# The last group of every attention layer in another written-out order, on four engines

**Profiler page.** One profiled execution on the slowest core, in us unless ns is written; L12 is line 12 of the kernel. 1 busy time (PEld: TensorE's weight loads), 2 busy tenths in 40 slices (PEclk: granted clock), 3 DMA queues, 4 the chain that ended last, 5 costly groups with the idle time before them and its releaser, 6 DMA issues.

```text
span 1899.6 us, 27518 instructions
## 1 busy us (share of the span) xinstructions
PE 1809.1 (95%) x8840; PEld 1454.7 (77%) x8840; DVE 1254.5 (66%) x2202; ACT 833.3 (44%) x2410; POOL 971.8 (51%) x808
## 2 busy tenths in 40 slices
PE   5999999789888999999999999899999999999998
PEld 3777878667466888888888877778888888888777
DVE  6565555396687666666666668876666666666585
ACT  4455555362423444444443545134444444444441
POOL 2122222137256565665665664465656746756542
PEclk9999999899689999999999999899999999999999
DMA  5000010002111011110110101111101101101001
GB/s 187 16 23 26 22 27 15 17 4 96 34 40 31 26 44 33 33 44 17 50 39 17 55 17 46 37 28 29 44 28 39 39 17 55 35 20 55 17 18 45
DMA packets 37140, 69.46 MB, mean 37 GB/s; under 512 B 4394, under 2 KB 6186, under 8 KB 36946
## 3 DMA queue, kind: packets, MB, share of 16 engines
q1 hardware_dynamic: 37074, 68.61, 12.3%
HBM read 66.50 MB, written 2.10 MB: 36 GB/s over the span
## 4 chain that ended last, share of the span: by engine, by line
PE 62%; DVE 4%; POOL 2%; issue 2%; ACT 0%; POOLq 0%; DVEq 0%
PE ps L357 19%; PE ps L359 18%; PE ps L358 18%; PE ps L544 3%; PE ps L563 3%; PE ps L506 1%; POOL rope_a L2362 1%; DVE xn L1095 0%; DVE rope_b L1166 0%; DVE rope_b L1165 0%; DVE ot_lo L1201 0%; POOL rstd L2326 0%; POOL wo_loL L2334 0%; DVE rope_a L1164 0%; PE ps L476 0%
## 5 line engine op out<-in xcount | busy, mean ns | idle before, releaser
L2380 POOL TENSOR_TENSOR probs<-probs,rsums 128x512 f32<-128x512 f32 (+1 forms) x160 | 194.8, 1218 | 325.7 <-DVE rsums L1191 325.7
L2362 POOL TENSOR_TENSOR rope_a<-rope_a,rope_b 128x512 f32<-128x512 f32 x160 | 206.9, 1293 | 170.0 <-DVE rope_b L1166 170.0
L357 PE MATMUL ps<-wo_hiL,ot_hi 128*128 128x512 f32 x608 | 249.4, 410 | 8.9 <-DVE ot_lo L1206 4.6
L357 PE MATMUL ps<-xt_hi,wq_hiL 128*128 128x512 f32 x608 | 243.3, 400 | 1.7 <-DVE xt_lo L1102 1.5
L359 PE MATMUL ps<-wo_hiL,ot_lo 128*128 128x512 f32 x608 | 240.7, 396 | 0.0
L358 PE MATMUL ps<-wo_loL,ot_hi 128*128 128x512 f32 x608 | 240.6, 396 | 0.0
L359 PE MATMUL ps<-xt_hi,wq_loL 128*128 128x512 f32 x608 | 238.8, 393 | 0.0
L358 PE MATMUL ps<-xt_lo,wq_hiL 128*128 128x512 f32 x608 | 238.0, 392 | 0.0
L1877 ACT ACTIVATE probs<-ps,negmax 128x128 f32<-128x128 f32 x512 | 182.0, 372 | 90.7 <-DVE negmax L1173 90.4
L1894 ACT CAST ot_hi<-ps 128x512 fp32r<-128x512 f32 (+1 forms) x160 | 90.7, 567 | 274.6 <-PE ps L359 274.2
L2374 POOL TENSOR_TENSOR q_loL<-rope_a,q_hiL 128x512 fp32r<-128x512 f32 x128 | 164.4, 1295 | 29.5 <-ACT q_hiL L1864 29.5
(11 more groups left out here) (221 smaller groups left out, 4387.0 us busy)
## 6 DMA issues: line engine op xcount, KB each, us to landing
raw<-in_L_proj SPq DMA_DIRECT2D x108, 256.0 KB, 2.6
raw<-in_L_out SPq DMA_DIRECT2D x76, 256.0 KB, 2.6
raw<-in_F_w SPq DMA_DIRECT2D x16, 256.0 KB, 2.7
x<-in_x SPq DMA_DIRECT2D x8, 256.0 KB, 4.4
ct_raw<-in_ctx_t SPq DMA_DIRECT2D x4, 512.0 KB, 6.6
cn_raw<-in_ctx SPq DMA_DIRECT2D x8, 256.0 KB, 8.3
out<-x SPq DMA_DIRECT2D x8, 256.0 KB, 2.0
raw<-in_L_kv SPq DMA_DIRECT2D x8, 192.0 KB, 2.5
```

Source lines behind the costliest of these rows:

```text
L357: pe.matmul(dst, l_hi, r_hi, start=start, stop=False)
L2362: gp.tensor_tensor(rope_a[:, a], rope_a[:, a], rope_b[:], ALU.add).then_inc(L.s_rsum, 1)
L2380: gp.tensor_tensor(pv, pv, rsums[:, b % 2].unsqueeze(2).to_broadcast([P, GH, L.keys]), ALU.mult).then_inc(L.s_p, 1)
```

**Old kernel.**

- median of 3 runs: 1903.8 us (1902.8 to 1908.13)
- profiled execution, its own time: 1901.7 us
- its span in the trace: 1899.6 us
- PE busy: 1809.1 us, 95% of the span
- DVE busy: 1254.5 us, 66%
- POOL busy: 971.8 us, 51%
- ACT busy: 833.3 us, 44%
- chain that ended last: PE 62%, DVE 4%, POOL 2%, issue 2%

**Reference program.**

```python
x = x + tanh(g_xattn[0]) * L0_xattn(layernorm(x), ctx)      # 16 heads of 96, keys: context and latents
x = x + tanh(g_ffn[0])   * L0_ffn(layernorm(x))             # linear + mixture of low-rank experts
...
x = x + tanh(g_xattn[2]) * L2_xattn(layernorm(x), ctx, ctx, pos, mask)   # 32 heads of 128, rotary
x = x + tanh(g_ffn[2])   * L2_ffn(layernorm(x))
x = x + tanh(g_xattn[3]) * L3_xattn(layernorm(x), ctx, ctx)              # 32 heads of 128, rotary, causal
x = x + tanh(g_ffn[3])   * L3_ffn(layernorm(x))

def L2_xattn(query, key, value, ...):
    q = (query @ Wq).reshape(nb, S, 32, 128); k = (key @ Wk)...; v = (value @ Wv)...
    q = q * cos + rotate_half(q) * sin;       k = k * cos + rotate_half(k) * sin
    attn = softmax(where(mask == 0, -1e9, q @ k.T / sqrt(128)))
    return (attn @ v).reshape(nb, S, 32 * 128) @ Wo
```

**Modification.** The same operations are issued, in another order on each engine. In both last groups PE now begins with `scores(0)`, and the fillers that stood in one row at its head stand between the first batches; the lists of DVE, ACT and POOL are reordered to match. In layer 0 ACT takes the exponentials of batch 0 ahead of the projection tiles, and tile (0, 0) ahead of tile (0, 1). Nothing outside the last groups is changed.

```diff
                 def packed_last(i):                    # PE, layer 0
+                    scores(0, i)
                     fillers(0, i, only=0)
                     fillers(0, i, only=1)
+                    scores(1, i)
                     fillers(1, i, only=0)
+                    transposes(0, i)
                     fillers(1, i, only=1)
+                    heads_out(0, i)
                     fillers(2, i, only=0)
-                    scores(0, i)
-                    scores(1, i)
-                    transposes(0, i)
-                    fillers(2, i, only=1)
-                    heads_out(0, i)
                     scores(2, i)
                     transposes(1, i)
+                    fillers(2, i, only=1)
                     out_proj(0, i)
...
                 def last_group(i):                     # PE, layers 2 and 3
+                    scores(0, i)
+                    keys_queries(1, i)
                     fillers(0, i, only=0)
+                    scores(1, i)
+                    keys_queries(2, i)
                     fillers(0, i, only=1)
+                    keys_queries(3, i)
+                    transposes(0, i)
+                    scores(2, i)
                     fillers(1, i, only=0)
                     fillers(1, i, only=1)
-                    keys_queries(1, i)
+                    transposes(1, i)
+                    heads_out(0, i)
                     fillers(2, i, only=0)
-                    scores(0, i)
-                    scores(1, i)
-                    keys_queries(2, i)
-                    scores(2, i)
-                    keys_queries(3, i)
-                    transposes(0, i)
                     scores(3, i)
-                    heads_out(0, i)
-                    transposes(1, i)
                     out_proj(0, i)
...
                 def packed_last(i):                    # DVE, layer 0
+                    row_max(0, i)
+                    row_sum(0, i)
                     evacuate(0, 0, i)
-                    evacuate(1, 0, i)
-                    row_max(0, i)
-                    evacuate(1, 1, i)
-                    row_sum(0, i)
                     row_max(1, i)
                     pt_tail(0, i)
+                    evacuate(1, 0, i)
                     row_sum(1, i)
+                    evacuate(1, 1, i)
                     ot_tail(0, i)
...
                 def packed_last(i):                    # ACT, layer 0
                     head(7, 1, i, BEFORE)
+                    exps(0, i)
+                    head(0, 0, i)
                     head(0, 1, i)
+                    pt_head(0, i)
+                    head(1, 0, i)
                     wo_head(0, i)
-                    head(0, 0, i)
+                    wo_head(1, i)
+                    exps(1, i)
                     head(1, 1, i)
...
```

More of the change, by code:

```diff
@@ L657, in packed_last @@
                     out_proj(1, i)
-                    fillers(2, i, only=2)
                     heads_out(2, i)
                     scores(4, i)
+                    fillers(2, i, only=2)
                     transposes(3, i)
@@ L668, in packed_last @@
                     norm_transpose(after, 0)
+                    transposes(4, i)
                     out_proj(3, i)
@@ L673, in packed_last @@
                     out_proj(4, i)
+                    norm_transpose(after, 1)
                     heads_out(5, i)
-                    norm_transpose(after, 1)
                     scores(7, i)
@@ L678, in packed_last @@
                     out_proj(5, i)
+                    heads_out(6, i)
+                    transposes(7, i)
                     norm_transpose(after, 2)
-                    heads_out(6, i)
+                    out_proj(6, i)
                     norm_transpose(after, 3)
-                    transposes(7, i)
+                    norm_transpose(after, 4)
                     gates(0, 0)
-                    out_proj(6, i)
                     heads_out(7, i)
-                    norm_transpose(after, 4)
                     gates(0, 1)
@@ L782, in last_group @@
                     norm_transpose(after, 0)
+                    scores(6, i)
                     out_proj(3, i)
                     heads_out(4, i)
+                    scores(7, i)
+                    transposes(5, i)
                     norm_transpose(after, 1)
-                    transposes(5, i)
-                    scores(7, i)
                     out_proj(4, i)
                     heads_out(5, i)
-                    norm_transpose(after, 2)
                     transposes(6, i)
@@ L793, in last_group @@
                     heads_out(6, i)
+                    norm_transpose(after, 2)
                     transposes(7, i)
                     gates(int(phase[1]), 0)
+                    out_proj(6, i)
                     norm_transpose(after, 3)
-                    gates(int(phase[1]), 1)
-                    out_proj(6, i)
                     heads_out(7, i)
                     norm_transpose(after, 4)
+                    gates(int(phase[1]), 1)
                     gates(int(phase[1]), 2)
@@ L1298, in packed_last @@
                     pt_tail(3, i)
+                    residual(2, i)
                     norm_rows(after, 0)
+                    row_sum(4, i)
                     evacuate(2, 2, i)
-                    row_sum(4, i)
-                    residual(2, i)
-                    next_stats(1, i)
+                    next_stats(2, i)
                     ot_tail(3, i)
@@ L1306, in packed_last @@
                     pt_tail(4, i)
-                    next_stats(2, i)
+                    residual(3, i)
                     row_sum(5, i)
-                    residual(3, i)
                     norm_rows(after, 1)
-                    norm_tail(after, 0)
                     ot_tail(4, i)
@@ L1318, in packed_last @@
                     norm_rows(after, 2)
-                    norm_rows(after, 3)
                     ot_tail(5, i)
@@ L1322, in packed_last @@
                     pt_tail(6, i)
-                    norm_tail(after, 1)
+                    norm_tail(after, 0)
                     row_sum(7, i)
@@ L1326, in packed_last @@
                     next_stats(4, i)
+                    ot_tail(6, i)
+                    norm_rows(after, 3)
+                    norm_tail(after, 1)
+                    norm_rows(after, 4)
                     norm_tail(after, 2)
-                    ot_tail(6, i)
-                    norm_rows(after, 4)
                     pt_tail(7, i)
-                    norm_tail(after, 3)
                     residual(6, i)
                     next_stats(5, i)
-                    next_stats(6, i)
+                    norm_tail(after, 3)
+                    norm_tail(after, 4)
                     norm_rows(after, 5)
                     ot_tail(7, i)
-                    norm_tail(after, 4)
+                    next_stats(6, i)
                     norm_tail(after, 5)
@@ L1412, in last_group @@
                     row_sum(0, i)
+                    evacuate(0, 0, i)
+                    row_sum(1, i)
+                    pt_tail(0, i)
                     row_max(2, i)
-                    row_sum(1, i)
+                    evacuate(1, 0, i)
+                    evacuate(1, 1, i)
                     masked(3, i)
-                    pt_tail(0, i)
-                    evacuate(2, 0, i)
                     ot_tail(0, i)
-                    row_max(3, i)
                     pt_tail(1, i)
@@ L1421, in last_group @@
                     row_sum(2, i)
+                    row_max(3, i)
+                    evacuate(2, 0, i)
                     residual(0, i)
-                    row_sum(3, i)
                     ot_tail(1, i)
                     next_stats(0, i)
+                    pt_tail(2, i)
+                    norm_rows(after, 0)
+                    row_sum(3, i)
+                    residual(1, i)
                     masked(4, i)
-                    norm_rows(after, 0)
-                    pt_tail(2, i)
@@ L1429, in last_group @@
-                    residual(1, i)
+                    ot_tail(2, i)
+                    row_max(4, i)
+                    next_stats(1, i)
                     masked(5, i)
-                    row_max(4, i)
-                    ot_tail(2, i)
+                    row_sum(4, i)
                     pt_tail(3, i)
+                    residual(2, i)
+                    masked(6, i)
                     row_max(5, i)
-                    row_sum(4, i)
-                    masked(6, i)
-                    next_stats(1, i)
@@ L1438, in last_group @@
-                    residual(2, i)
+                    ot_tail(3, i)
+                    norm_rows(after, 1)
                     row_max(6, i)
-                    ot_tail(3, i)
-                    scale_bias(int(phase[1]))
                     row_sum(5, i)
-                    norm_rows(after, 1)
                     masked(7, i)
-                    row_sum(6, i)
                     pt_tail(4, i)
```

(149 more changed lines are left out.)

20 lines of the change are left out of this document (8 added, 12 removed).

**Forecast.** The prediction took PE to set the time. Its terms, 11 us (layer 0) + 3 (layer 2) + 5.5 (layer 3), made about 19 us, taken as 17, for 1887 us, with a range of 1877 to 1898 us.

**Outcome.** Run time went down by 1.4%.

The changed kernel takes 1877.8 us (median of 4 runs, 1876.2 to 1880.1), against 1905.9 us of the kernel before measured beside it: a ratio of 0.986, with a 95% interval of 0.985 to 0.988, or 28 us less. The ratio and its interval are estimated over the single executions and can differ from the quotient of the two medians by 0.1%. The two profiled executions differ by 23.6 us of span (1899.6 and 1876.0), and that difference is what the traces can place; the rest of the 28 us comes from the profiled execution of before, which was 4 us faster than the median beside it.

The account below looks back on a forecast made before the run.

Parts of the forecast that it names:

- The waits in layer 0's head, 8.8 us: Head of layer 0's last group: PE's waits of 3.7, 3.5 and 1.6 us should go, 8.8 us together.
- The clock in layer 0, 5 us lost and 3 us of it back: Around layer 0's last group: clock 0.95 over 100 us gives away about 5 us; 3 us expected back without the waits.
- The rotary layers, 3 us for layer 2 and 3.5 us of waits for layer 3: Layers 2 and 3: waits mostly go, some 3.5 us each; only 3 us counted in layer 2, DVE being full behind.
- Layer 3's clock, 3 us lost and 2 back: Around layer 3's last group: clock 0.96 over 77 us is worth 3 us, of which 2 us expected back.
- 1 us for a new wait in layer 0: Layer 0's last group: a new wait between the later batches, now with fewer fillers, may take 1 of 12 us.
- about 2 us for waits in the second half of each group: Second half of each last group: gain may turn into waits on DVE, so about 19 us is taken as 17.
- The way to the other side: Every last group: DVE late for masks and low halves, 3 us of waits and a clock drop, about 1911 us; slower 0.04.
- ACT's order of the first two tiles: Layer 0's head: the first wait, 3.7 us, came from ACT taking tile (0, 0) after (0, 1); the new list reverses this.

Follow-up runs that it names:

- the mixed kernel: New lists up to the first out_proj in all three last groups, remaining operations in their old order: 1885.2 us against 1905.9 us before, ratio 0.990.

**Why the prediction was right, and which terms were too small.**

**Main cause.** PE no longer stands idle at the head of each last group. In the old order the projections ran ahead of the first scores: PE waited among them for the banks they share, and behind them it stood still while DVE, ACT and POOL made the first batches ready. With the scores first, the same projections cover that time. The head of a group, the stretch from the operation of DVE that adds the last batch of the group before to `x` to the one that adds its own first batch, went from 39.9, 25.7 and 28.4 us in layers 0, 2 and 3 to 23.7, 19.6 and 19.6 us, with PE busy for all of it and the granted clock at 1.00. With the new lists in layer 0 alone the kernel took 0.84% less (18.5 us by the medians), with those of layers 2 and 3 alone 0.55% less (11 us), and the full change 1.39% less. That the heads carry it is shown too: new heads with the rest of the lists in the old order took 20.7 us less than before, and old heads with the rest in the new order 10.6 us more. The last 7 us need the rest of the lists, the groups' tails, reordered as well; a tail ends where the base products begin, the first products of the feed-forward block behind.

**The forecast.** Its terms were 11 us for layer 0, 3 us for layer 2 and 5.5 us for layer 3, 19.5 us in all, of which it took 17 us. The measured time is 28 us less by the medians, 23.6 us in the two traces, with 1877.8 us just inside the range that began at 1877 us. The mechanism was right: the waits went, and the clock came back with them. That the sum stayed within the range owes something to two errors that worked against each other, waits priced too low and too little taken off for what was given back. Its terms one by one:

- *The waits in layer 0's head, 8.8 us: too small.* They went, and with them a wait of 0.56 us for the low half of the heads' output and one of 0.23 us for that of the probabilities. At a clock of 1.00 on both sides the head is 12.2 us shorter (35.9 us with the waits filled by matmuls, 23.7 us in the new order), of which about 1 us came back in the tail. Idle time in the trace is not the whole price of a wait: matmuls overlap, 0.39 us long and 0.23 us from start to start. A matmul that waits loses that overlap, 0.16 us. Layer 2's head shows the whole price: six waits with 4.8 us of idle time went, and 6.1 us of the stretch, 0.22 us beside the idle time for each wait.
- *The clock in layer 0, 5 us lost and 3 us of it back: about right.* All that was lost came back in the head. With unused matmuls in the three waits and no other change, the granted clock went from 0.87 to 1.00 and the head from 39.9 to 35.9 us; the kernel took 3.8 us less, with an interval of 0.2 to 7 us. So 4.0 us was the price of the clock in that head in the traced execution of before. In two other traces with the same order and the same 9.6 us of idle time the clock was 0.91 and the head 37.8 and 38.3 us long, which makes the price 2.0 and 2.4 us. The Trainium skill's page "TensorE: Matmul & The Clock Gate", in "The HAM clock gate", says that the default state is the slow one and that activity releases it. This trace agrees: matmuls of 512 columns behind the waits of 3.7 and 3.5 us start 0.43 us apart in place of 0.23 us, and they don't where the waits are filled. But of the three traces with both waits, one has no slow matmuls behind the wait of 3.7 us.
- *The rotary layers, 3 us for layer 2 and 3.5 us of waits for layer 3: too small.* Their heads gave 6.1 us each, without the clock: the wait of 0.85 us at the value transposes, the waits of 0.94, 0.88 and 0.36 us for the masked scores and those of 0.41 and 1.32 us behind them all went, with the lost overlap of six waits. The forecast had taken the two largest groups and rounded the others down.
- *Layer 3's clock, 3 us lost and 2 back: right for the traced execution alone.* The dip to 0.88 in that head was there in the profiled execution of before and in none of the four other traces whose layer 3 had the old head: there it takes 25.7 us and not 28.4 us. So the 2.7 us that it makes in the difference between the two pages can't be counted on. The waits of that head, 4.5 to 4.8 us, are the same in all five, so these waits alone don't bring the dip about.

**What was given back.** The forecast took off 1 us for a new wait in layer 0 and about 2 us for waits in the second half of each group. The traces show more: 0.3, 1.9 and 2.7 us in the three tails, and 1.4 us in layer 0's base products, where the clock is now 0.94 and was 1.00. Of these the last is not shown to come from the new order, since two of the five traces with the old head in layer 0 have 32.6 and 32.9 us there as well, at 0.95, against 33.2 us now. PE's waits in the tail are 4.5 us in layer 0 and were 6.3 us, but 3.9 and 3.4 us in the rotary layers and were 2.7 and 2.2 us.

**The way to the other side** was DVE too late for the masks and the low halves between the closer batches, 3 us in every last group. With the new lists as a whole it happens in small: PE waits 1.8 us in each rotary tail for the low half of the heads' output, where it had waited 0.3 us. With new tails behind old heads it waits 3.6 us there, and the kernel is 10.6 us slower than before. The reordered tails are not a second gain. They belong to a group begun early, and are worth 7 us there; a part of the 7 us is what the mixed kernel loses at its seam, a wait of 2.8 us for POOL in each rotary tail that neither whole order has.

**ACT's order of the first two tiles**, named in the forecast as the cause of the 3.7 us wait, is its cause: exchanging the two alone shortened the wait to 0.8 us and the head by 5.8 us. Yet the kernel's time was only 0.08% less, with an interval from 0.2% less to 0.04% more (by the medians 0.2% less). Its trace has the loss spread over stretches that the edit doesn't touch. The largest is 3.2 us in layer 3's feed-forward block, where the slow clock fell behind a wait for DVE, and no longer ahead of it, where it had cost nothing; in the same trace layer 3's head is 2.7 us shorter. Whether the edit moved these spells or each execution has its own was not tested.

**What to carry to other kernels.**

When a block of independent work stands beside a dependent chain on the busiest engine, issue the chain's first link first and let the block cover its latency; price each wait at its idle time, the lost overlap and the slow clock behind it. Reorder the lists of the other engines with it, for the whole stretch: half of such a change can cost more than it gives. A gain of a few microseconds at one place can be hidden by slow spells of the clock at others, so measure the whole time, over many executions, too.

**What the runs showed of the hardware.**

A spell of slow clock costs nothing where another engine sets the time, and what it adds to the matmuls where TensorE does. In the base products of layer 3's feed-forward block the granted clock was 0.76 over the 6.9 us ahead of a wait for DVE in the kernel before, and 1.00 behind it; in the trace with one exchange of operations, 1,500 us earlier, it was 1.00 ahead of the wait and 0.88 behind. The first part took 6.9 us in both, the second 25.9 and 29.0 us.

Where such spells fall differs from trace to trace, in stretches that have the same order and the same waits. Layer 0's old head, with 9.6 us of idle time each time, took 39.9, 38.3 and 37.8 us, at a clock of 0.87, 0.91 and 0.91. Layer 3's old head took 28.4 us in one of five traces and 25.7 us in four. Layer 3's base products took 31.3 us with the new lists in layers 2 and 3 alone, 31.4 us with the full change, 32.2 us in two other kernels, 32.7 us before, and 35.9 to 36.0 us with the single exchange on ACT, with new heads and old tails, and with old heads and new tails. The whole kernel before, executed 19 times beside the changed ones, took 1899.1 to 1909.6 us, and its mean granted clock went from 0.981 to 0.976 with it. So a difference of a few microseconds between two traces, far from the edit, is not shown to be the edit's doing.

The Trainium skill, "TensorE: Matmul & The Clock Gate", in "The HAM clock gate", says that the count of slow matmuls at a kernel's start varies from run to run. The traces here, one of each kernel, don't settle that for the start; in the middle of the kernel they show the clock of one and the same head at 0.87 and at 0.91.
